# A graph layer with an expert feed-forward: the expert stage adds its rows straight into the output

## The edit

The combination stage and `y_rows` are gone. The attention stages store x to the output instead of `x2_rows`, and the expert stage adds each tile's weighted rows there, with an indirect DMA that accumulates. The node's eight weights are stored behind its row of `xf` (520 instead of 512 numbers), so the gather brings them along, and the weight is multiplied into the layer norm. Each accumulating transfer waits until the one before it has landed. Empty places of a list point to 128 spare rows. In the expert stage w1 becomes the stationary operand, so that the hidden values come out transposed and need no transposing, with b1 as the bias of ScalarE's ReLU; ScalarE copies the expert's w1 from the array of all experts into a buffer ahead of that. GpSimd's addition of b2 and VectorE's normalizing step change engines: VectorE adds b2, ScalarE normalizes. The lists of nodes reach their index buffers by small DMAs. The loops of all engines are skewed by up to eight tiles.

The core of the diff (indentation shortened):

```diff
-x2_rows = dram("x2_rows", [NP, D])
 res_rows = dram("res_rows", [NP, D])
-xf_rows = dram("xf_rows", [NP, D])
-y_rows = dram("y_rows", [ST * P, D])
+xf_rows = dram("xf_rows", [NP + P, D + NE])
...
-    sp.dma_start(x2_rows[ds(t * P, P), :], x2[s][:]).then_inc(x2_out[s], 16)
+    sp.dma_start(out[ds(t * P, P), :], x2[s][:]).then_inc(x2_out[s], 16)
-    sp.dma_start(xf_rows[ds(t * P, P), :], xf[s][:]).then_inc(xf_out[s], 16)
+    sp.dma_start(xf_rows[ds(t * P, P), 0:D], xf[s][:]).then_inc(xf_out[s], 16)
...
+    sp.wait_ge(nobody_ready, 1)
+    sp.dma_start(xf_rows[NP:NP + P, :], nobody[:]).then_inc(kept, 16)
+    sp.dma_start(out[NP:NP + P, :], nobody[:, 0:D]).then_inc(kept, 16)
+    sp.wait_ge(weight_ready, 1)
+    sp.dma_start(xf_rows[0:NP, D:D + NE].rearrange("(t p) e -> p t e", p=P), weight[:]).then_inc(kept, 16)
+    sp.wait_ge(kept, 48)
...
+    V.tensor_tensor(spare[:], pick[:, 0], every_expert(gates[:, 0, :]), ALU.mult)
+    step(V.tensor_tensor(weight[:], pick[:, 1], every_expert(gates[:, 1, :]), ALU.mult))
+    V.tensor_tensor(weight[:], weight[:], spare[:], ALU.add).then_inc(weight_ready, 1)
...
-    step(V.tensor_copy(token_of[:], token_ps[:, 0:P]))
+    step(V.tensor_scalar(unlisted[:], token_ps[:, 0:P], 0.0, C["nobody"], ALU.is_equal, ALU.mult))
+    step(V.scalar_tensor_tensor(token_f[:], token_ps[:, 0:P], -1.0, unlisted[:], ALU.add, ALU.add))
+    step(V.tensor_copy(token_of[:], token_f[:]))
...
+R4 = 4
+rows, gate = ring(R4, "xs", [P, D + NE]), ring(R4, "gate", [P, 2])
+idx_get, idx_add = ring(R4, "idx_get", [P, 1], I32), ring(R4, "idx_add", [P, 1], I32)
+w1_now, rowsT, hidT = ring(2, "w1_now", [P, KC, F]), ring(2, "xsT", [P, KC, P]), ring(2, "hidT", [P, FC, P])
+z, zn, y = ring(2, "z", [P, D]), ring(2, "zn", [P, D]), ring(2, "y", [P, D])
+zbn, zmv, zsd, zrn = ring(2, "zbn", [P, 6]), ring(2, "zmv", [P, 2]), ring(2, "zsd", [P, 2]), ring(2, "zrn", [P, 2])
+T_ps, hid_ps, o_ps = ([psum(ep, f"{n}{s}") for s in (0, 1)] for n in ("xT_ps", "hid_ps", "o_ps"))
+def experts(eng, t, n):
+    _, found = nc.values_load_multi_w_load_instructions(expert_of[:, ds(t, n)], [eng.engine], min_val=0, max_val=NE - 1)
+    return found
+def halves(s, i):
+    return s % 2, 2 * i + s // 2
...
     def _(sp):
-        sp.wait_ge(y_out[0], 16 * (ST // 2 + 2))
-        sp.wait_ge(y_out[1], 16 * (ST // 2 + 1))
+        for now, _, _, _, back4, *_ in lagged(sp, ST, 8, 1, R4):
+            if now:
+                t, b, i = now
+                if not isinstance(t, int) or t >= R4:
+                    hold(sp, rows_in[b], 16 * i)
+                sp.dma_start(idx_get[b][:], token_of[:, ds(t, 1)]).then_inc(get_in[b], 16)
+            if back4:
+                t, b, i = back4
+                s, i2 = halves(b, i)
+                if not isinstance(t, int) or t >= R4:
+                    hold(sp, y_out[s], 16 * i2 - 16)
+                sp.dma_start(idx_add[b][:], token_of[:, ds(t, 1)]).then_inc(add_in[b], 16)
     def _(pool):
...
-            hold(pool, T_done, t + 1)
-            hold(pool, z0_ready, t + 1)
-            nc.gpsimd.tensor_copy(idx2[s][:], token_of[:, ds(t, 1)]).then_inc(idx_copied, 1)
-            hold(pool, idx_copied, t + 1)
-            nc.gpsimd.indirect_dma_start(rows[s][:], None, xf_rows, bass.IndirectOffsetOnAxis(ap=idx2[s][:, 0:1], axis=0)).then_inc(rows_in[s], 16)
-        def base(t, s, i):
-            e = expert(pool, t)
-            pool.wait_ge(rows_in[s], 16 * i + 16)
-            pool.wait_ge(z_ready, t + 1)
-            nc.gpsimd.tensor_tensor(z0[s][:], rows[s][:], b2[:, ds(e, 1), :].rearrange("p o d -> p (o d)"), ALU.add).then_inc(z0_ready, 1)
...
-    def _(act):
-        def turned(t, s):
-            act.wait_ge(T_done, t + 3)
-            act.wait_ge(hid_done, t + 1)
-            nc.scalar.copy(rowsT[s][:], T_ps[:]).then_inc(T_ready, 1)
-        def relu(t, s):
-            act.wait_ge(hid_done, t + 3)
-            act.wait_ge(hT_done, t + 1)
-            nc.scalar.activation(hid[s][:], hid_ps[s][:, 0:F], ACT.Relu).then_inc(hid_ready, 1)
-        turned(0, 0)
-        turned(1, 1)
-        relu(0, 0)
-        for t, s, i in tiles(act, ST):
-            act.wait_ge(hT_done, t + 3)
-            act.wait_ge(o_done, t + 1)
-            nc.scalar.copy(hidT[s][:], hT_ps[:, 0:F]).then_inc(hT_ready, 1)
-            if not isinstance(t, int):
-                relu(t + 1, 1 - s)
-                turned(t + 2, s)
+        for now, _, _, _, back4, _, back6 in lagged(pool, ST, 6, 1, R4):
+            if now:
+                t, b, i = now
+                hold(pool, get_in[b], 16 * i + 16)
+                hold(pool, z0_ready, t + 1)
+                nc.gpsimd.indirect_dma_start(rows[b][:], None, xf_rows, bass.IndirectOffsetOnAxis(ap=idx_get[b][:, 0:1], axis=0)).then_inc(rows_in[b], 16)
+            if back6:
+                t, b, i = back6
+                s, i2 = halves(b, i)
+                if not isinstance(t, int) or t > 0:
+                    hold(pool, y_out[1 - s], 16 * i2 + 16 * s)
+                hold(pool, add_in[b], 16 * i + 16)
+                hold(pool, y_ready, t + 3)
+                nc.gpsimd.indirect_dma_start(out, bass.IndirectOffsetOnAxis(ap=idx_add[b][:, 0:1], axis=0), y[s][:], None,
+                                             compute_op=ALU.add).then_inc(y_out[s], 16)
+            if back4:
+                t, b, i = back4
+                s = b % 2
+                pool.wait_ge(zmv_ready, t + 1)
+                pool.wait_ge(zrn_ready, t + 1)
+                nc.gpsimd.tensor_tensor(zsd[s][:, 0:1], zmv[s][:, 1:2], C["ffn_eps"], ALU.add).then_inc(zvar_ready, 1)
+                pool.wait_ge(zvar_ready, t + 1)
+                nc.gpsimd.tensor_tensor(zsd[s][:, 1:2], zsd[s][:, 0:1], C["minus_half"], ALU.pow).then_inc(zsd_ready, 1)
+        pool.wait_ge(y_out[0], 16 * (ST // 2 + 1))
+        pool.wait_ge(y_out[1], 16 * (ST // 2))
     def _(pe):
...
-            for f in range(FC):
-                last = nc.tensor.transpose(hT_ps[:, f * P:(f + 1) * P], hid[s][:, f * P:(f + 1) * P], C["ident"])
-            last.then_inc(hT_done, 1)
...
-            nc.tensor.matmul(hid_ps[s][:, 0:F], C["ones_row"][0:1, :], b1[:, ds(e, 1), :].rearrange("p o f -> p (o f)"),
-                             start=False, stop=True).then_inc(hid_done, 1)
...
+        for now, back, back2 in lagged(pe, ST, 2, 1, R4):
+            if now:
+                t, b, i = now
+                s = b % 2
+                pe.wait_ge(rows_in[b], 16 * i + 16)
+                pe.wait_ge(T_ready, t + 1)
+                for c in range(KC):
+                    last = nc.tensor.transpose(T_ps[s][:, c * P:(c + 1) * P], rows[b][:, c * P:(c + 1) * P], C["ident"])
+                last.then_inc(T_done, 1)
+            if back:
+                t, b, i = back
+                s = b % 2
+                pe.wait_ge(T_ready, t + 3)
+                pe.wait_ge(w1_ready, t + 1)
+                pe.wait_ge(hid_ready, t + 1)
+                for f in range(FC):
+                    for c in range(KC):
+                        last = nc.tensor.matmul(hid_ps[s][:, f * P:(f + 1) * P], w1_now[s][:, c, f * P:(f + 1) * P], rowsT[s][:, c, :],
+                                                start=(c == 0), stop=(c == KC - 1))
+                last.then_inc(hid_done, 1)
+            if back2:
+                t, b, i = back2
+                s = b % 2
+                (e,) = experts(pe, t, 1)
+                pe.wait_ge(hid_ready, t + 3)
+                pe.wait_ge(z0_ready, t + 3)
+                for f in range(FC):
+                    last = nc.tensor.matmul(o_ps[s][:], hidT[s][:, f, :], w2[:, ds(e, 1), f, :].rearrange("p o d -> p (o d)"),
+                                            start=(f == 0), stop=(f == FC - 1))
+                last.then_inc(o_done, 1)
+    def _(act):
...
+        for now, back, _, back3 in lagged(act, ST, 3, 1, R4):
+            if now:
+                t, b, i = now
+                s = b % 2
+                act.wait_ge(T_done, t + 3)
+                act.wait_ge(hid_done, t + 1)
+                nc.scalar.copy(rowsT[s][:].rearrange("p c k -> p (c k)"), T_ps[s][:]).then_inc(T_ready, 1)
+            if now and back:
+                e, new = experts(act, back[0], 2)
+            elif now:
+                (new,) = experts(act, now[0], 1)
+            elif back:
+                (e,) = experts(act, back[0], 1)
+            if back:
+                t, b, i = back
+                s = b % 2
+                hold(act, hid_done, t + 3)
+                hold(act, o_done, t + 1)
+                for f in range(FC):
+                    last = nc.scalar.activation(hidT[s][:, f, :], hid_ps[s][:, f * P:(f + 1) * P], ACT.Relu,
+                                                bias=b1[:, ds(e, 1), f:f + 1].rearrange("p o f -> p (o f)"))
+                last.then_inc(hid_ready, 1)
+            if now:
+                t, b, i = now
```

(186 more changed lines are left out.)

42 lines of the change are left out of this document (3 added, 39 removed).

## The program it belongs to

```python
logits = xf @ router_w
gate_vals, idx = jax.lax.top_k(logits, 2)
gates = jax.nn.softmax(gate_vals, axis=-1)
for e in range(8):
    h = relu(xf @ w1[e] + b1[e]) @ w2[e] + b2[e]      # 512 -> 256 -> 512
    y = layernorm(xf + h, gamma[e], beta[e])
    out = out + sum(where(idx == e, gates, 0.0), -1)[:, None] * y
x = x + out
```

## Baseline

| | |
|---|---|
| median of 3 runs | 3626.35 us |
| lowest, highest | 3626.31, 3765.68 us |
| time of the profiled execution | 3632.92 us |
| its span in the trace | 3630.9 us |
| granted TensorE clock, mean | 0.92 |
| busy: TensorE matmul, VectorE, ScalarE, GpSimd | 2913.2, 2248.6, 1302.0, 1823.8 us |

### One profiled run, no edit

One profiled execution on the slowest core, in us unless ns is written; L12 is line 12 of the kernel. 1 busy time (PEld: TensorE's weight loads), 2 busy tenths in 40 slices (PEclk: granted clock), 3 DMA queues, 4 the chain that ended last, 5 costly groups with the idle time before them and its releaser, 6 DMA issues. The chain is left out here.

```text
span 3630.9 us, 72249 instructions
## 1 busy us (share of the span) xinstructions
PE 2913.2 (80%) x12590; PEld 1635.4 (45%) x12591; DVE 2248.6 (62%) x5341; ACT 1302.0 (36%) x3592; POOL 1823.8 (50%) x2089
## 2 busy tenths in 40 slices
PE   4989899999955778788888889889858999999300
PEld 4955576666632223333333334444335555555100
DVE  4467797777774444555555556666655777777533
ACT  2545411111102455555555555655510222222000
POOL 1255501122223666666666666666611666666444
PEclk9999999999977999999999999999966999999755
DMA  4345400111113666666676666676650222222577
GB/s 161 90 136 164 137 15 32 38 40 46 52 49 103 179 187 192 193 202 192 205 214 207 207 211 211 203 219 206 212 228 20 92 92 90 92 90 92 154 230 225
DMA packets 210477, 518.42 MB, mean 143 GB/s; under 512 B 32241, under 2 KB 44900, under 8 KB 209159
## 3 DMA queue, kind: packets, MB, share of 16 engines
q0 software_dynamic: 93472, 318.59, 29.1%
q1 hardware_dynamic: 109911, 186.56, 15.9%
q10 hardware_dynamic: 7056, 12.85, 0.9%
HBM read 425.86 MB, written 92.02 MB: 143 GB/s over the span
## 5 line engine op out<-in xcount | busy, mean ns | idle before, releaser
L927 POOL DMA_INDIRECT rows<-h_rows,idx x954 | 943.7, 989 | 553.9 <-issue 245.8
L1038 PE MATMUL acc_ps<-rows,W 128*128 128x512 f32 x1908 | 986.6, 647 | 226.7 <-DVE W L1140 143.3
L1038 PEld LDWEIGHTS acc_ps<-rows,W 128*128 128x128 f32 x1908 | 345.1, 200 | 810.9 <-issue 687.4
L1134 DVE TENSOR_TENSOR e_top<-e_pos,e_neg 128x384 f32<-128x384 f32 x318 | 172.8, 555 | 495.5 <-ACT e_neg L970 472.9
L969 ACT ACTIVATE e_pos<-pqb,es_col 128x128 f32<-128x128 f32 x954 | 372.8, 391 | 19.0 <-issue 0.4
L970 ACT ACTIVATE e_neg<-pqb,es_col 128x128 f32<-128x128 f32 x954 | 367.8, 386 | 0.0
L959 ACT COPY idx<-src_col 128x2 int32 x477 | 87.1, 190 | 649.9 <-SPq L910 592.9
L689 DVE TENSOR_SCALAR masked<-p_window,dst_col,hi_col 128x128 f32<-128x128 f32 x954 | 260.4, 343 | 43.4 <-DVE p_window L681 41.6
L667 POOL MEMSET top<- 128x768 f32 x48 | 35.4, 737 | 485.7 <-DVE folded L697 485.7
L1140 DVE SCALAR_TENSOR_TENSOR W<-window,dst_col,e_top 128x128 f32<-128x128 f32 x954 | 264.2, 344 | 0.3 <-PE acc_ps L1038 0.2
L1473 PE MATMUL hid_ps<-w,xsT 128*128 x840 | 210.6, 394 | 56.5 <-ACT xsT L1437 56.0
(11 more groups left out here) (251 smaller groups left out, 4669.1 us busy)
## 6 DMA issues: line engine op xcount, KB each, us to landing
y_rows<-y SPq DMA_DIRECT2D x105, 256.0 KB, 2.0
lo_row<-src_lo SPq DMA_DIRECT2D x102, 256.0 KB, 3.3
rows<-h_rows,idx POOLq DMA_INDIRECT x954, 3.8
xb<-in_x SPq DMA_DIRECT2D x49, 256.0 KB, 2.6
h_rows<-hb SPq DMA_DIRECT2D x49, 256.0 KB, 2.1
fold_w<-in_x SPq DMA_DIRECT2D x49, 256.0 KB, 2.7
res_rows<-fold_w SPq DMA_DIRECT2D x49, 256.0 KB, 2.0
a_own<-h_rows SPq DMA_DIRECT2D x49, 256.0 KB
```

What stands on the lines that cost most here:

```text
L927: nc.gpsimd.indirect_dma_start(G[j][:], None, h_rows, bass.IndirectOffsetOnAxis(ap=idx[:, j:j + 1], axis=0)).then_inc(row_in[j], 16)
L1038: nc.tensor.matmul(acc_ps[s][:], W[:, j, :], G[j][:], start=(opens and j == 0), stop=(j == VT - 1), skip_group_check=True).then_inc(row_us ...
```

## Expected

The prediction took the chain of accumulating scatters, 5.6 to 5.7 us a tile, as the expert stage's new limit. It summed 3626 - 240 (combination) + 20 (drain) - 15 (expert stage) = 3390 us, range 3290 to 3490 us.

## On the chip

Change in run time: -5.1%.

| | before | after |
|---|---|---|
| median | 3630.7 us (8 runs) | 3443.69 us (8 runs) |
| lowest, highest | 3625.79, 3765.68 us | 3442.17, 3449.26 us |
| profiled execution, its span | 3632.92, 3630.9 us | 3449.11, 3447.3 us |

The ratio is 0.9488 with a 95% interval of 0.9477 to 0.9500: 5.1% faster, 187 us. The predicted 3390 us is 54 us too low; the range of 3290 to 3490 us holds the time. One of the eight runs before, 3765.68 us, was a slow one; the other seven lie between 3625.79 and 3636.04 us.

A forecast was written before the change was run, and what follows sets the result against it.

The forecast's parts named there:

- the routing stage, whose additions were predicted to cost nothing: Routing stage: the additions the change makes there run beside its other work, so no time was added to the sum.
- The combination, predicted at 240 us: Stage after the expert stage: TensorE idle, VectorE busy a third of the time, waiting for gathers; removing it saves 240 us.
- The drain, predicted at 20 us: End of the new expert pipeline: its drain, a few tiles deep, gives back an estimated 20 us.
- TensorE, predicted at a floor of 4.5 us: Expert stage: without bias matmul and hidden transposes, together 1.1 us a tile, TensorE's floor falls to about 4.5 us.
- The accumulating scatter, predicted as the new limit at 5.6 to 5.7 us a tile: Expert stage: each scatter waits for the one before; 4.5 us landing plus 1.2 us issue and waiting set the pace.
- The rival of a landing of 7.5 us: Scatter lands in 7.5 us: 8.7 us a tile, 315 us more, about 3720 us; slower by over 2% had 0.05.
- VectorE, predicted at 5 us a tile: Expert stage: VectorE has 4.3 us of work and, with its register loads, 5 us a tile.
- The expert stage, predicted to gain 15 us: Expert stage: gains next to nothing, 105 x 0.15 = 15 us, since TensorE's freed time isn't collected.
- The multiplication by gamma beside GpSimd's large addition: Expert stage, VectorE: beside that addition, now gone, it took 1.2 us where bn_stats took 0.7 on as many elements.
- The price of accumulating, predicted as 1 us of landing: Scatter in the expert stage: reading what it adds to makes it land in 4.5 us, a plain gather in 3.5 us.
- ScalarE's copy of w1, called off the path: Expert stage: ScalarE's copy of the expert's w1 is off the path; no time was counted for it.

## Afterwards

### Why the prediction was right, and where its sum was off

**The main cause.** The time fell because the combination stage is gone. With that stage cut from the kernel before and nothing else changed but where x is stored, the time went from 3629.3 to 3397.4 us, 232 us less. The change gives back 45 us of that: its expert stage takes 5.98 us a tile where it took 5.72 (27 us over 104 tiles), its longer pipeline takes 28.2 us from VectorE's last addition of the second matmul's result to the end where the cut kernel takes 11.8 (16 us), and the routing stage, whose additions were predicted to cost nothing, takes about 1.5 us more.

**The combination, predicted at 240 us.** Right in kind and 8 us too large: I took the expert stage to end near 3391 us, but its last tile was sent to HBM at 3399.4 us. In the combination TensorE was idle, and VectorE was busy a third of the time and waited 140.6 us for the gathers. The stores of the tiles (first and last start) and that wait (us, times, longest) in the kernel before:

```profile
L1393 SPq DMA_DIRECT2D y_rows<-y x105: 332/332/349, 2809.2 to 3399.4; - x105
DVE part L1556 <- DMA ya<-y_rows,idx: 140.6, 30, 10.2
```

**The drain, predicted at 20 us.** 16 us.

**TensorE, predicted at a floor of 4.5 us.** Its busy time went from 452.5 to 370.6 us in 500 us, which is 5.2 and 4.4 us a tile. That the freed time would not be collected was right: TensorE now waits 129 us of 500 for the gather.

**The accumulating scatter, predicted as the new limit at 5.6 to 5.7 us a tile.** The mechanism is there, and its size was too small: one scatter starts 5.9 us after the one before, 4.9 us to land and 1.0 us to issue, against predicted 4.5 and 1.2. The rival of a landing of 7.5 us did not come true. But the scatter is not the limit alone. With scatters to two targets in turn, so that none waits for the one just before, the time fell by 0.3% only, and the pace to 5.89 us. The Trainium skill, "DMA: Bandwidth & Descriptors", section "Rules for kernel authors", says that an accumulating DMA reads its destination and writes it later with nothing holding the bytes in between, so another access of the same bytes must wait for its semaphore. No run here lets two scatters to one tensor overlap, so none shows a lost addition.

**VectorE, predicted at 5 us a tile.** This term failed most, and with it the view that the scatter was the one limit. I gave its register loads 0.7 us. Reading three entries of the list of experts takes four steps of 0.75, 0.19, 0.19 and 0.18 us one after the other, and with the waits beside them VectorE stands idle 2.1 us a tile (173.9 us in 83 tiles). One round is 3.8 us from a tile's first small copy to the end of its statistics and about 2.0 us to the next tile's first copy: 5.8 us, nearly the 5.9 us of the scatters. With the loads taken out this idle time fell to 0.3 us a tile, and still the whole kernel gained only 0.2%, since the scatters held it at 5.85 us a tile. Only with both limits taken away did it gain 53 us (3385.7 us beside a kernel before of 3624.8, at 5.49 us a tile).

**The expert stage, predicted to gain 15 us.** It lost 27 us, and that swing of 42 us is most of the 54 us by which the forecast was too low; 8 us more are the combination's and 4 us the median before, which was 3630.7 us instead of 3626; the drain takes 4 us off again. Two nearly equal limits hid each other. Each by itself would already have lost time: from its first to its last addition the stage takes 607.9 us with only the scatters' wait, 612.7 us with only VectorE's rounds and 621.7 us with both, where the kernel before took 594.6. So both sizes were too small, and correcting one of them would not have given the forecast pace. The sum was also more hopeful than its own terms: it took 0.15 us off each tile, where 5.6 to 5.7 us against 5.73 gives 0.13 at most. The total came out inside the range because the combination, which was sized well, is worth several times these errors.

**The multiplication by gamma beside GpSimd's large addition.** The suspicion held: with that addition gone it takes 0.69 us where it took 1.20 on average, and the kernel before took 0.69 and about 1.7 us in turn, the long one where GpSimd's addition had started just before. The Trainium skill, "SBUF — State Buffer", section "Who interferes with whom", says that a VectorE instruction with two SBUF inputs contends with a GpSimd instruction that reads SBUF; the traces agree, 1201 ns before and 687 ns after.

**The price of accumulating, predicted as 1 us of landing.** It is larger and in two places. On the kernel without register loads, a scatter that writes instead of adding lands in 2.8 us instead of 4.7, and GpSimd is done sooner: from the start of the scatter to the end of the small addition behind it, after which comes the step that VectorE waits for, it takes 1.24 us instead of 1.80. The kernel then takes 3335.9 us, 0.9197 of the kernel before instead of 0.9467: 98 us. How this divides was not tried by itself. The kernel without register loads and with two targets, in which GpSimd hardly waits for a landing either, stands at 0.9341, so an estimate from these ratios is 46 us for the wait for the landing and 52 us for GpSimd's time. The Trainium skill, "DMA: Bandwidth & Descriptors", section "Anatomy of one DMA — SWDGE (gpsimd) path", puts a DMA from GpSimd at 2.0 us plus its bytes at 436 GB/s, which for 256 KB is an estimate of 2.6 us; the plain scatter's 2.8 us is near that, while the gather's 3.8 us and the accumulating scatter's 4.7 us are not.

**ScalarE's copy of w1, called off the path.** Right: it takes 1.04 us a tile, the matmuls behind it have no idle time before them, and ScalarE waits 224 us of 500 for VectorE.

### What to carry to other kernels

Cutting a stage that waits for gathers paid nearly what its stretch of the trace showed, 232 us of 240, but its work has to fit into the waits of the stage that takes it over. Count each engine's whole round there, register loads and holds too, not its busy time: when no engine is busy enough to explain the pace (74% at most here), look for sequences of equal length, and take both away in one experiment, since here either alone gave 0.2 to 0.3% and both together 1.5%. An accumulating scatter that must wait for the one before costs its landing and its issue, 5.9 us for 256 KB here, and it held GpSimd 0.56 us longer than a plain one.

### What the runs showed of the hardware that was not expected

Reading entries of a list in SBUF into VectorE's registers held that engine for 1.3 us a tile: the read of three entries shows as one step of 0.75 us and three of about 0.19 us, and without it VectorE's idle time fell from 2.1 to 0.3 us a tile. An accumulating indirect DMA of 128 rows of 2 KB landed in 4.7 to 4.8 us, the same one without the addition in 2.8 us. GpSimd's instruction for it took 1.58 and 1.01 us. With the accumulation the one-column addition behind it starts about 0.5 us before that instruction ends in the trace and takes 0.75 us, without it 0.20 us; from the start of the one to the end of the other it was 1.80 and 1.24 us.
